# Expert layer in a two-layer transformer kernel: the last 96 inner columns of eight experts packed into six full chunks, with a new order of work

## The chip, the cores and the metric

The kernel runs on the eight cores of one Trainium2 chip, the same program on each, with no exchange between cores: each core takes one of the eight sequences of 512 tokens. The metric is the device time of the slowest core in microseconds, lower is better. Before the change the median of 3 runs was 332.15 us (332.84, 332.15 and 329.83).

A core has five engines that each work through their own list of instructions in order and wait for one another on semaphores: TensorE (PE, matrix products), VectorE (DVE), ScalarE (ACT), GpSimd (POOL) and SyncE (SP, which here does nothing but issue DMAs).

## The reference

Each core computes, for its 512 tokens of width 128, four blocks, each behind a layer norm and with a residual: a local attention of 16 heads of width 8 mixed with a pooled attention; a mixture of eight experts; a state-space layer; and two layers of windowed attention with a feed-forward part. The change is in the mixture of experts:

```python
H, I, E, TOP_K = 128, 352, 8, 2
logits = x @ router_w.T
probs = jax.nn.softmax(logits, axis=-1)
top_w, top_idx = jax.lax.top_k(probs, TOP_K)
w_te = jnp.einsum('tk,tke->te', top_w, one_hot(top_idx, E))
g = jnp.einsum('th,eih->tei', x, gate_w)
u = jnp.einsum('th,eih->tei', x, up_w)
h = jax.nn.silu(g) * u
y = jnp.einsum('tei,ehi,te->th', h, down_w, w_te)
```

All eight experts are computed densely for every token, with 352 inner columns each, and the two chosen ones are told apart by the weight `w_te` alone, which is zero for the other six.

## The kernel before, in words

**Halves.** The 512 tokens lie as four tiles of 128. From the experts on, the kernel works in two halves h = 0 and 1 of 256 tokens (`TH`), and the second half's experts run beside the first half's state-space layer and first windowed attention. The last two layers are cut the same way into four parts j = 0 to 3 (layer 0 half 0, layer 0 half 1, layer 1 half 0, layer 1 half 1).

**One chunk of an expert.** The inner width of 352 is cut into chunks of 128, 128 and 96 (`E_CHUNKS`), so there are 24 chunks in a half and 48 in all. For chunk c of half h:

- PE multiplies the gate weights (L1021) and the up weights (L1022) with the 256 token columns into one PSUM bank; two banks alternate. Everything is float32, so each product is two passes in the trace.
- ACT takes the tanh of half the gate part (L735) and copies the up part to SBUF (L736).
- DVE forms (tanh + 1) times gate (L1517), twice the SiLU. This, counted by `m_silu`, frees the PSUM bank.
- POOL multiplies it with the copied up part (L589) into `hid`, which has two slots as well.
- PE multiplies `hid` with the down weights (L1034), two tiles of tokens, into a sum over the three chunks of one expert.
- Behind every third chunk DVE adds the expert's sum to the residual x, times the token's weight for this expert (L1529), a scalar per token, since tokens lie along the partitions there.

**Router.** The logits come from PE (L1011); DVE ranks them and makes `w_te` (L1494 to L1509), with one exponential on ACT (L728).

**What sets the order.** Every engine's program is written out by going through numbered steps. A piece of work is placed at a step by a table entry (`CHUNK_AT`, `PAIR_AT`, `UNIT_AT` and so on, one entry per item) plus a lag for its stage. The numbers say nothing but who comes before whom on each engine; all else is semaphores.

**Around it.** In front of the experts lies the local attention (PE L929, L944, L959 and L962; DVE L1394 and L1395; ACT L691 and L700; POOL L507) with the pooled attention beside it (DVE L1404 to L1410, the exponential ACT L760, the transposes PE L1086, ACT L764, PE L1094). Behind it, each part j has projections (PE L1273, L1285), rope and norms on DVE (L1695, L1701, L1705, the small steps L1668 to L1679, and L1716), transposes (PE L1295), four windows of scores (L1170), and a feed-forward part (L1232 to L1252).

**SP** loads all weights in the first 50 us; later it only copies value rows within the chip (`vte<-vt`, L458 to L461) and stores the result, in order.

Of the kernel before, what the change touches and what calls it, by code (L numbers as in the profile page):

```python
# [10 lines left out]
F32 = mybir.dt.float32  # L11
# [24 lines left out]
E_CHUNKS = [(0, 128), (128, 128), (256, 96)]  # L36
NCH = NE * len(E_CHUNKS)

# [19 lines left out]
def build(nc, io, out):  # L58
    with ExitStack() as ctx:
# [146 lines left out]
        w_te = sb("w_te", [P, NT, NE])  # L206

# [26 lines left out]
        rqt, lat_ot, remote = vte[0:32, 0], vte[0:32, 1], vte[:, 2]  # L234

# [43 lines left out]
        def b4(i):  # L279
# [36 lines left out]
            "m_made", "m_tanh", "m_silu", "m_hid", "m_down", "m_added"))  # L316
        rope_ready, omega_made, turn_start, turn_made, turn_back, turn_turned = (sem(n) for n in (
# [20 lines left out]
        def at(j, name, n):  # L338
# [6 lines left out]
        START_AT, PAIRS_AT, POOLED_AT = -3579, 1697, 1697  # L345
        COLUMN_AT = [-1246, -1105, -969, -891, -476, -429, -275, -213]
        PAIR_AT = [1434, 1468, 1474, 1711, 1728, 1743, 1789, 1800, 1822, 1825, 1836, 1863, 1880, 1913, 1919,
                   1975, 1985, 1987, 2015, 2064, 2107, 2110, 2167, 2170, 2243, 2246, 2291, 2299, 2404, 2650,
                   2689, 2694]
        QUAD_AT = [1711, 1743, 1800, 1825, 1863, 1913, 1975, 1987, 2064, 2110, 2170, 2246, 2299, 2650, 2694,  # L350
                   2727]
        TAIL_AT = [2137, 2935]
        CHUNK_AT = [
# [4 lines left out]
        ]  # L358
        SSM_AT = [4123, 5102]
        UNIT_AT = [  # L360
            [4450, 4457, 4505, 4535],
            [6580, 6615, 6631, 6671],
            [6785, 6822, 6857, 6888],
            [7947, 8108, 8198, 8250],
        ]
        WINDOW_AT = [
            [4899, 4971, 5037, 5091],
            [6765, 6800, 6832, 6885],
            [7088, 7120, 7217, 7262],
            [10257, 10444, 10698, 10911],  # L370
        ]
        FF_AT = [6117, 7263, 8146, 13287]
        FIRST_STEP, END_STEP = -4618, 14362
# [67 lines left out]
        def _(sp):  # L441
# [20 lines left out]

            for j in range(4):
                even_values(j)
# [9 lines left out]
        def _(pool):  # L474
# [71 lines left out]
            def front(s):  # L546
                for _ in once(s, START_AT, 749):
# [6 lines left out]
                for k in placed(s, COLUMN_AT[0:7], -261):  # L554
                    turn_tables(k)
                for _ in once(s, PAIRS_AT, 44):
                    turn_tables(7)
                for _ in once(s, PAIRS_AT, 147):
                    turn_tables(8)
                for _ in once(s, PAIRS_AT, 203):  # L560
# [5 lines left out]
                for q in placed(s, QUAD_AT, 27):  # L566
                    weights_of_block(q)
                for _ in once(s, POOLED_AT, 359):
# [5 lines left out]
                for _ in once(s, PAIRS_AT, 381):  # L574
# [5 lines left out]
                for h in range(NH):  # L580
                    for _ in once(s, TAIL_AT[h], (398, 146)[h]):
                        inverse_deviation(1 + h, TT)
                    for c in placed(s, CHUNK_AT[h], (14, -12)[h]):

                        n, k = E_CHUNKS[c % 3][1], h * NCH + c
# [3 lines left out]
                        G.tensor_tensor(hid[0:n, k % 2, :], sil[0:n, k % 2, :], up[0:n, k % 2, :],  # L589
                                        ALU.mult).then_inc(m_hid, 1)  # L590
                for i in placed(s, [SSM_AT[0] + 16 * i for i in range(4)], -191):
# [50 lines left out]
            def rear(s):  # L642
                for h in range(NH):
                    for _ in once(s, SSM_AT[h], (-34, -389)[h]):
                        inverse_deviation_rear(0, h, s_var, h + 1, s_rstd)
                    for _ in once(s, SSM_AT[h], (58, 433)[h]):
                        skip_path(h)
                    for _ in once(s, SSM_AT[h], (184, 627)[h]):
                        inverse_deviation_rear(1, h, y_var, h + 1, y_rstd)
                for j in range(4):  # L650
                    for _ in once(s, FF_AT[j], (93, -155, 17, -675)[j]):
                        inverse_deviation_rear(2, j % 2, d["f_var"], j + 1, d["f_rstd"])
                    for _ in once(s, FF_AT[j], (-563, -190, -386, -883)[j]):
                        with_bias(j)
                    for i in placed(s, WINDOW_AT[j], (-164, -89, -38, 1098)[j]):
                        weights(j, i)
                    for u in placed(s, UNIT_AT[j], (-63, -267, -186, 677)[j]):
# [9 lines left out]
        def _(act):  # L667
# [41 lines left out]
            def tail(s, h):  # L709
                half = slice(h * TH, (h + 1) * TH)  # L710
                for _ in once(s, TAIL_AT[h], (80, -38)[h]):
# [3 lines left out]
                for _ in once(s, TAIL_AT[h], (98, 93)[h]):  # L715
# [3 lines left out]
                for _ in once(s, TAIL_AT[h], (408, 460)[h]):  # L719
# [4 lines left out]
            def experts(s, h):  # L724
                for _ in once(s, CHUNK_AT[h][0], (-51, -93)[h]):
# [3 lines left out]
                for c in placed(s, CHUNK_AT[h], (-5, 40)[h]):  # L729

                    n, k = E_CHUNKS[c % 3][1], h * NCH + c
# [3 lines left out]
                    A.activation(sil[0:n, k % 2, :], ps[0:n, k % 2, 0:TH], ACT.Tanh, scale=0.5)  # L735
                    A.copy(up[0:n, k % 2, :], ps[0:n, k % 2, TH:2 * TH]).then_inc(m_tanh, 1)  # L736

            def front(s):
                for _ in once(s, START_AT, -421):
# [1189 lines left out]
```

## Time and profile before

| | |
|---|---|
| median of 3 runs | 332.15 us |
| lowest, highest | 329.83, 332.84 us |
| the profiled execution | 330.02 us |
| its span, first to last instruction, slowest core | 328.0 us |
| spans of the eight cores | 324.3 to 328.0 us |
| mean granted TensorE clock of the cores | 0.869 to 0.880 |
| PE busy | 265.4 us (81%) |
| DVE busy | 202.2 us (62%) |
| ACT, POOL busy | 149.9 us (46%), 151.7 us (46%) |

The rows of the trace come from the slowest core, core 0, and one execution. Times in it are us from the start of the span. A timeline row gives start, duration (of all instructions merged in it), engine, line, operation, output and inputs, the count, and in brackets how long the engine had been idle before it and which instruction of which engine ended that. A granted clock of 1.00 is the 2.4 GHz level of TensorE, 0.50 the 1.2 GHz level.

### The profile page before, as it was taken

How to read it: one execution, taken by the hardware profiler on the slowest of the kernel's cores; microseconds unless marked ns; L12 is line 12 of the kernel's file. 1: busy time of each engine (PE TensorE's matmuls, PEld its weight loads, DVE VectorE, ACT ScalarE, POOL GpSimd, SP SyncE). 2: the span in 40 equal slices, each digit the busy share in tenths (PEclk: the TensorE clock that was granted, in tenths of full speed). 3: DMA queues.
4: the chain of work that ended last, by engine and by line, in shares of the span. 5: the costliest groups of instructions: out<-in, count | busy, mean ns of one | idle time of the engine just before them, and what ended most of it. 6: DMA issues, size and time to landing. Idle time of an engine off the chain costs nothing. (4 is left out here: it accounts for less than half of the span.)

```text
span 328.0 us, 5170 instructions; the slowest of 8 cores (324.3 to 328.0 us)
## 1 busy us (share of the span) xinstructions
PE 265.4 (81%) x1684; PEld 192.7 (59%) x1685; DVE 202.2 (62%) x599; ACT 149.9 (46%) x430; POOL 151.7 (46%) x241
## 2 busy tenths in 40 slices
PE   5896899977999998999977859667779897277744
PEld 1343676555788977887656645323668763166533
DVE  2589723586738548676896351999694449923222
ACT  1343534465544543546445606235575924146330
POOL 2898866654265588855534530423443324203120
PEclk9799555599599999999979996987799999858978
DMA  5379980000000000000000000201000001000000
GB/s 122 67 211 345 311 222 25 0 2 0 2 0 2 2 1 2 0 0 20 14 1 2 0 2 0 65 0 33 0 3 2 0 3 43 22 16 1 2 0 16
DMA packets 10699, 12.79 MB, mean 39 GB/s; under 512 B 4464, under 2 KB 8624, under 8 KB 10288
## 3 DMA queue, kind: packets, MB, share of 16 engines
q1 hardware_dynamic: 10672, 12.47, 13.5%
q8 instruction: 13, 0.21, 0.3%
q14 instruction: 14, 0.11, 0.1%
HBM read 10.63 MB, written 0.26 MB: 33 GB/s over the span
## 5 line engine op out<-in xcount | busy, mean ns | idle before, releaser
L589 POOL TENSOR_TENSOR low<-low,wqk 128x256 f32<-128x256 f32 (+1 forms) x48 | 35.1, 739 | 30.5 <-PE ps L1034 15.2
L618 POOL TENSOR_TENSOR qr<-rope_a,rope_b 128x512 f32<-128x512 f32 x16 | 20.5, 1280 | 38.2 <-DVE ss L1705 38.2
L625 POOL TENSOR_TENSOR rings<-rings,wmax 128x512 f32<-128x512 f32 x16 | 16.9, 1054 | 39.2 <-DVE wmax L1738 39.1
L735 ACT ACTIVATE low<-ps 128x256 f32<-128x256 f32 (+1 forms) x48 | 18.3, 382 | 33.8 <-PE ps L1022 21.8
L1517 DVE SCALAR_TENSOR_TENSOR low<-low,ps 128x256 f32<-128x256 f32 (+1 forms) x48 | 19.9, 417 | 21.6 <-ACT wqk L736 21.2
L1021 PE MATMUL ps<-xt,gate_w 128*128 128x256 f32 (+1 forms) x96 | 31.4, 411 | 1.7 <-DVE low L1517 1.7
L1034 PEld LDWEIGHTS ps<-down_w,low 128*128 128x128 f32 (+1 forms) x192 | 26.7, 191 | 9.2 <-POOL low L589 5.5
L1034 PE MATMUL ps<-down_w,low 128*128 128x128 f32 (+1 forms) x192 | 28.5, 279 | 3.6 <-POOL low L589 3.6
L507 POOL TENSOR_TENSOR rings<-rings,key_before 128x512 f32<-128x512 f32 x16 | 20.6, 1285 | 21.6 <-ACT rings L700 21.5
L1022 PE MATMUL ps<-xt,up_w 128*128 128x256 f32 (+1 forms) x96 | 30.1, 397 | 0.0
L827 ACT ACTIVATE rings<-ps,wmax 128x128 f32<-128x128 f32 x64 | 22.7, 376 | 10.7 <-DVE wmax L1731 10.6
L691 ACT ACTIVATE rings<-ps,maxes 128x128 f32<-128x128 f32 x64 | 19.5, 367 | 12.3 <-DVE maxes L1395 12.0
L1295 PE MATMUL ps<-ident,qr 128*128 128x128 f32 x64 | 13.2, 343 | 11.2 <-DVE qr L1716 9.5
L1285 PE MATMUL ps<-wqkv,ht 128*128 128x512 f32 x32 | 18.8, 673 | 3.5 <-DVE ss L1705 3.5
L1022 PEld LDWEIGHTS ps<-xt,up_w 128*128 128x128 f32 (+1 forms) x96 | 18.5, 193 | 3.9
L1170 PEld LDWEIGHTS ps<-room,q_bd 128*128 128x128 f32 x128 | 20.0, 224 | 0.9
L1170 PE MATMUL ps<-room,q_bd 128*128 128x128 f32 x128 | 19.7, 305 | 0.0
L1716 DVE TENSOR_TENSOR qr<-qr,nw 128x256 f32<-128x256 f32 x32 | 19.4, 628 | 0.3
L1295 PEld LDWEIGHTS ps<-ident,qr 128*128 128x128 f32 x64 | 9.0, 173 | 17.6 <-DVE qr L1716 16.4
L1394 DVE COPY_PREDICATED ps<-take_prev,ps 128x256 f32<-128x256 int32 x24 | 10.2, 424 | 14.9 <-PE ps L929 14.7
L1731 DVE TENSOR_REDUCE wmax<-ps 128x4 f32<-128x512 f32 x16 | 10.9, 686 | 12.6 <-PE ps L1170 12.6
L1021 PEld LDWEIGHTS ps<-xt,gate_w 128*128 128x128 f32 (+1 forms) x96 | 15.2, 189 | 4.8 <-DVE low L1517 3.3
(255 smaller groups left out, 613.0 us busy)
## 6 DMA issues: line engine op xcount, KB each, us to landing
down_w<-in_down_w SPq DMA_DIRECT2D x1, 1536.0 KB, 18.1
wqkv<-in_wqkv SPq DMA_DIRECT2D x2, 768.0 KB, 16.7
vte<-vt SPq DMA_DIRECT2D x12, 128.0 KB, 2.3
gate_w<-in_gate_w SPq DMA_DIRECT2D x1, 1408.0 KB, 12.0
up_w<-in_up_w SPq DMA_DIRECT2D x1, 1408.0 KB, 15.5
w<-in_w SPq DMA_DIRECT2D x2, 341.0 KB, 12.2
wqk<-in_wqk SPq DMA_DIRECT2D x1, 512.0 KB, 4.6
wo<-in_wo SPq DMA_DIRECT2D x2, 256.0 KB, 16.7
```

The costliest lines, as they stand in the source:

```text
L507: G.tensor_tensor(p_cur[:, q % 2], pt[:, q % 2], key_before[:].unsqueeze(1).to_broadcast([P, 4, P]), ALU.mult).then_inc(a_cur, 1)
L589: G.tensor_tensor(hid[0:n, k % 2, :], sil[0:n, k % 2, :], up[0:n, k % 2, :], ALU.mult).then_inc(m_hid, 1)
L618: G.tensor_tensor(qr[:, u, :], rope_a[u % 2][:], rope_b[u % 2][:], ALU.add).then_inc(d["rot"], 1)
L691: last = A.activation(prob[:, q % 2, first + a], ps[:, pair_bank(p), a * 2 * P + P:(a + 1) * 2 * P], ACT.Exp, bias=maxes[:, p % 4, a:a + 1])
L827: last = A.activation(probs[:, w % 4, n * P:(n + 1) * P], ps[:, score_bank(j, i), n * P:(n + 1) * P], ACT.Exp, bias=wmax[:, w % 4, n:n + 1 ...
L1021: T.matmul(ps[0:n, k % 2, 0:TH], gate_w[:, lo:lo + n], xt_h, start=True, stop=True)
L1022: T.matmul(ps[0:n, k % 2, TH:2 * TH], up_w[:, lo:lo + n], xt_h, start=True, stop=True).then_inc(m_made, 1)
L1034: last = T.matmul(ps[:, 2 + ge % 2, i * P:(i + 1) * P], hid[0:n, k % 2, i * P:(i + 1) * P], down_w[0:n, c, :], start=(c % 3 == 0 and i == ...
L1170: last = T.matmul(ps[:, bank_, n * P:(n + 1) * P], q_bd[:, n, w].rearrange("p h q -> p (h q)"), kt[:, n, first:first + P], start=False, st ...
L1295: last = T.transpose(ps[:, turned_bank(j), n * P:(n + 1) * P], qr[:, u, n * P:(n + 1) * P], ident[:])
L1517: V.scalar_tensor_tensor(sil[0:n, k % 2, :], sil[0:n, k % 2, :], 1.0, ps[0:n, k % 2, 0:TH], ALU.add, ALU.mult).then_inc(m_silu, 1)
L1716: last = V.tensor_tensor(q[:, a:a + 4], q[:, a:a + 4], nw[:, 1, 8 * u + a:8 * u + a + 4].unsqueeze(2) .to_broadcast([P, 4, W]), ALU.mult)
```

## The change

**Packing.** Of each expert, 256 inner columns stay as two whole chunks (0 to 15). The remaining 96 columns of the eight experts, 768 in all, are laid one behind another and cut into six chunks of 128 (16 to 21), so a half has 22 chunks and the kernel 44. The weights are stored in that order by the host function that lays them out. A packed chunk holds columns of two experts.

**Weights of the packed chunks.** One scalar per token no longer does, since a packed chunk's down product adds up two experts. So its columns are weighted before the down product. In `hid`'s layout the inner columns lie along the partitions and the tokens along the row, and the weight has to lie the same way: SP stores `w_te` to device memory with rows and columns swapped (two DMAs of 128 x 8 single elements per half), waits until they have landed, and reads each expert's row of 256 weights back, repeated over the partitions of its columns (twelve DMAs per half: 96, 64 or 32 partitions of 1 KB). They land in parts of `vt` and `vte` (`w_rest`).

**Per packed chunk.** ACT leaves out the copy of the up part. DVE multiplies the up part from PSUM with the spread weights into `up`, directly behind the SiLU step, and waits once per half for the twelve DMAs ahead of the first of these. All six packed chunks go into one sum, a ninth, that DVE adds to x without a scalar.

```diff
-E_CHUNKS = [(0, 128), (128, 128), (256, 96)]
-NCH = NE * len(E_CHUNKS)
+E_WHOLE = 256
+E_REST = FI - E_WHOLE
+N_WHOLE = NE * E_WHOLE // 128
+N_REST = NE * E_REST // 128
+NCH = N_WHOLE + N_REST
+N_SUMS = NE + 1
+LAST = [2 * e + 1 for e in range(NE)] + [NCH - 1]
...
+            def rest_weights(h):
+                sp.wait_ge(w_made, h + 1)
+                for i in range(TT):
+                    sp.dma_start(w_rows[h, :, i * P:(i + 1) * P].rearrange("e p -> p e"), w_te[:, TT * h + i],
+                                 allow_slow_non_contiguous=True).then_inc(w_stored, 16)
+                if h:
+                    sp.wait_ge(m_silu, NCH)
+                else:
+                    sp.wait_ge(rem_ready, 1)
+                sp.wait_ge(w_stored, 16 * TT * (h + 1))
+                for e, r, lo, hi in rest_pieces:
+                    sp.dma_start(w_rest[r][lo - P * r:hi - P * r], w_rows[h, e].partition_broadcast(hi - lo)
+                                 ).then_inc(w_spread[h], 16)
+            for h in range(NH):
+                rest_weights(h)
             for j in range(4):
                 even_values(j)
...
-                    A.activation(sil[0:n, k % 2, :], ps[0:n, k % 2, 0:TH], ACT.Tanh, scale=0.5)
-                    A.copy(up[0:n, k % 2, :], ps[0:n, k % 2, TH:2 * TH]).then_inc(m_tanh, 1)
+                    last = A.activation(sil[:, k % 2, :], ps[:, k % 2, 0:TH], ACT.Tanh, scale=0.5)
+                    if c < N_WHOLE:
+                        last = A.copy(up[:, k % 2, :], ps[:, k % 2, TH:2 * TH])
+                    last.then_inc(m_tanh, 1)
...
+                    if c == N_WHOLE:
+                        dve.wait_ge(w_spread[h], 16 * len(rest_pieces))
+                    if c >= N_WHOLE:
+                        last = V.tensor_tensor(up[:, k % 2, :], ps[:, k % 2, TH:2 * TH], w_rest[c - N_WHOLE], ALU.mult)
+                    last.then_inc(m_silu, 1)
...
-        START_AT, PAIRS_AT, POOLED_AT = -3579, 1697, 1697
+        START_AT, PAIRS_AT, POOLED_AT = -4941, 2246, 2163
```

**Order.** All tables and lags of the program are replaced (the last two lines of the diff stand for some 150). Three places matter here. In the rows below a name is what the instruction writes and reads; `low<-low,ps` on DVE is the SiLU step of a chunk, `wqk<-ps,vt` or `wqk<-ps,vte` the new multiplication by spread weights, `x<-ps,w_te,x` an expert's sum, `qr<-qr,nw` the norm of the rotated queries and keys, `rings<-...` the local attention, `ident,vt` the transposes of the pooled attention's probabilities.

On DVE at the end of the second half's experts, before (the last three chunks, each between norm steps):

```order
L1716 TENSOR_TENSOR qr<-qr,nw 128x256
L1675 TENSOR_TENSOR nw<-nw 128x16
L1677 SCALAR_TENSOR_TENSOR nw<-nw 128x16
L1679 SCALAR_TENSOR_TENSOR nw<-nw 128x16
L1517 SCALAR_TENSOR_TENSOR low<-low,ps 128x256
L1716 TENSOR_TENSOR qr<-qr,nw 128x256 x2
L1529 SCALAR_TENSOR_TENSOR x<-ps,w_te,x 128x128 x2
L1517 SCALAR_TENSOR_TENSOR low<-low,ps 128x256
L1716 TENSOR_TENSOR qr<-qr,nw 128x256 x2
L1517 SCALAR_TENSOR_TENSOR low<-low,ps 96x256
L1529 SCALAR_TENSOR_TENSOR x<-ps,w_te,x 128x128 x2
```

and now:

```order
L1762 TENSOR_TENSOR qr<-qr,nw 128x256 x4
L1551 SCALAR_TENSOR_TENSOR low<-low,ps 128x256
L1556 TENSOR_TENSOR wqk<-ps,vte 128x256
L1551 SCALAR_TENSOR_TENSOR low<-low,ps 128x256
L1556 TENSOR_TENSOR wqk<-ps,vte 128x256
L1574 TENSOR_TENSOR x<-ps,x 128x128 x2
L1649 BN_STATS stats_r<-x 128x6 x2
```

The last two chunks, with their new multiplications, now stand behind all norm steps of part 0. From the first rope step of part 0 to the last chunk there are eight SiLU steps on DVE both before and now, and six multiplications more; ahead of that rope step there are 40 chunks before and 36 now.

On PE in the front, at the first blocks of the local attention, before:

```order
L929 MATMUL ps<-qk 128x128 x4
L944 MATMUL ps<-ident,rings 128x128 x4
L929 MATMUL ps<-qk 128x128 x2
L944 MATMUL ps<-ident,rings 128x128 x4
L929 MATMUL ps<-qk 128x128 x4
L1086 MATMUL ps<-ident,vt 128x128 x8
```

and now:

```order
L963 MATMUL ps<-qk 128x128 x4
L978 MATMUL ps<-ident,rings 128x128 x4
L963 MATMUL ps<-qk 128x128 x2
L1120 MATMUL ps<-ident,vt 128x128 x8
L963 MATMUL ps<-qk 128x128 x2
L978 MATMUL ps<-ident,rings 128x128 x4
```

The pooled attention's eight transposes, which wait for the exponential on ACT alone, now stand ahead of the second block of the local attention, which waits for more.

On DVE in the middle of the rear, where part 1 ends and part 2 begins, before:

```order
L1695 TENSOR_TENSOR rope_a<-ps,rope_c 128x512
L1701 TENSOR_TENSOR rope_b<-ps,rope_s 128x8x32 x2
L1705 TENSOR_REDUCE ss<-room 128x8
L1716 TENSOR_TENSOR qr<-qr,nw 128x256 x2
L1695 TENSOR_TENSOR rope_a<-ps,rope_c 128x512
L1701 TENSOR_TENSOR rope_b<-ps,rope_s 128x8x32 x2
L1705 TENSOR_REDUCE ss<-room 128x8
L1716 TENSOR_TENSOR qr<-qr,nw 128x256 x2
```

and now:

```order
L1762 TENSOR_TENSOR qr<-qr,nw 128x256 x4
L1741 TENSOR_TENSOR rope_a<-ps,rope_c 128x512
L1747 TENSOR_TENSOR rope_b<-ps,rope_s 128x8x32 x2
L1751 TENSOR_REDUCE ss<-room 128x8
L1741 TENSOR_TENSOR rope_a<-ps,rope_c 128x512
L1747 TENSOR_TENSOR rope_b<-ps,rope_s 128x8x32 x2
L1751 TENSOR_REDUCE ss<-room 128x8
```

Part 1's norms now come ahead of part 2's rope. On PE, part 1's first query and key projection (L1285 before) now stands one place ahead of its first value projection (L1273 before). The second half's router weights are made on DVE behind two of the second half's SiLU steps (before: behind all of the first half's), those of the first half behind four (before: behind none).

## Rows read from the trace of the kernel before

**Rows 1.** page, 40 slices of the span: PE busy, granted clock, in tenths
```profile
PE   5896899977999998999977859667779897277744
PEclk9799555599599999999979996987799999858978
```

**Rows 2.** busy us of each engine by stage, granted clock, DMA share, GB/s
```profile
0.00:34.00 34.00, 24.54 (x89) 11.44 (x91) 22.76 (x66) 13.09 (x24) 23.36 (x84) 0.91 0.66 189
34.00:66.00 32.00, 31.48 (x196) 21.63 (x196) 14.09 (x34) 14.15 (x42) 23.01 (x26) 0.50 0.45 133
66.00:84.50 18.50, 14.56 (x147) 10.03 (x145) 14.85 (x43) 10.81 (x34) 7.71 (x8) 0.95 0.00 1
84.50:150.90 66.40, 64.20 (x402) 54.20 (x402) 41.30 (x127) 31.39 (x96) 41.98 (x63) 0.96 0.00 1
150.90:173.60 22.70, 19.74 (x98) 14.52 (x96) 20.86 (x62) 11.02 (x26) 11.73 (x13) 0.92 0.05 13
173.60:328.00 154.40, 110.88 (x762) 80.93 (x760) 88.38 (x269) 69.41 (x213) 43.96 (x49) 0.88 0.05 11
```

**Rows 3.** timeline, experts on PE: start, us, engine, line, operation, count
```profile
105.57 0.59 PE L1021 MATMUL ps<-xt,gate_w 128*96 128x256 f32 x2
106.00 0.59 PE L1022 MATMUL ps<-xt,up_w 128*96 128x256 f32 x2
107.30 1.05 PE L1034 MATMUL ps<-down_w,low 128*128 128x128 f32 x8
108.19 0.60 PE L1021 MATMUL ps<-xt,gate_w 128*128 128x256 f32 x2
```

**Rows 4.** timeline, PE: long idles in the expert stretch, a slower matmul
```profile
126.31 0.70 PE L1021 MATMUL ps<-xt,gate_w 128*128 128x256 f32 x2 [0.96 <-DVE low L1517]
...
166.63 0.71 PE L1034 MATMUL ps<-down_w,low 96*128 96x128 f32 x4 [2.09 <-POOL low L589]
168.56 1.06 PE L1022 MATMUL ps<-xt,up_w 128*128 128x256 f32 x2
```

**Rows 5.** groups by line and form, DVE: count | busy us, mean ns
```profile
L1517 DVE SCALAR_TENSOR_TENSOR low<-low,ps 128x256 f32<-128x256 f32 x32 | 13.3, 418 | 15.1 <-ACT wqk L736 14.9
L1529 DVE SCALAR_TENSOR_TENSOR x<-ps,w_te,x 128x128 f32<-128x128 f32 x32 | 9.6, 342 | 3.4 <-PE ps L1034 3.4
L1465 DVE TENSOR_TENSOR x<-ps,xr 128x256 f32<-128x256 f32 x2 | 0.8, 418 | 0.2 <-PE ps L988 0.2
```

**Rows 6.** timeline, DVE: gate steps of chunks 3 and 16; a pair
```profile
93.03 0.42 DVE L1517 SCALAR_TENSOR_TENSOR low<-low,ps 128x256 f32<-128x256 f32 x1 [0.45 <-ACT wqk L736]
...
113.92 0.42 DVE L1517 SCALAR_TENSOR_TENSOR low<-low,ps 128x256 f32<-128x256 f32 x1 [0.76 <-ACT wqk L736]
...
160.10 0.74 DVE L1517 SCALAR_TENSOR_TENSOR low<-low,ps 128x256 f32<-128x256 f32 x2
```

**Rows 7.** DMA: the queue; a copy with its landing; an issue on SP
```profile
q1 hardware_dynamic: 10672, 12.47, 13.5%
vte<-vt SPq DMA_DIRECT2D x12, 128.0 KB, 2.3
42.55 0.43 SPq L448 DMA_DIRECT2D win_mask<-in_win_mask  x1
```

**Rows 8.** timeline, front: an exponential on ACT, and PE's longest idle
```profile
31.75 1.06 ACT L760 ACTIVATE vt<-vt 128x1024 f32<-128x1024 f32 x1 [3.62 <-DVE vt L1410]
...
33.94 1.09 PE L944 MATMUL ps<-ident,rings 128*128 128x128 f32 x4 [3.85 <-ACT rings L700]
```

**Rows 9.** timeline, rear, part 1: two projections on PE, first rope step
```profile
202.47 1.02 PE L1273 MATMUL ps<-wqkv,ht 128*128 128x512 f32 x2
203.33 1.02 PE L1285 MATMUL ps<-wqkv,ht 128*128 128x512 f32 x2
...
205.02 0.69 DVE L1695 TENSOR_TENSOR rope_a<-ps,rope_c 128x512 f32<-128x512 f32 x1 [1.01 <-ACT room L799]
```

More of the change, by code:

```diff
@@ L546, in front @@
             def front(s):
-                for _ in once(s, START_AT, 749):
+                for _ in once(s, START_AT, 1141):
                     inverse_deviation(0, NT)
@@ L966, in tail @@
                 b = 4 * h
-                for _ in once(s, TAIL_AT[h], (-57, -121)[h]):
+                for _ in once(s, TAIL_AT[h], (-184, -224)[h]):
                     pe.wait_ge(a_out, TT * (h + 1))
@@ L976, in tail @@
                     last.then_inc(a_back, 1)
[L977 removed]
+                for _ in once(s, TAIL_AT[h], (40, 52)[h]):
                     pe.wait_ge(mixed_ready, h + 1)
@@ L1081, in front @@
                     last.then_inc(l_scores, 1)
-                for _ in once(s, POOLED_AT, 91):
+                for _ in once(s, POOLED_AT, -28):
                     pe.wait_ge(l_probs, 1)
@@ L1088, in front @@
                     last.then_inc(l_turned, 1)
-                for _ in once(s, POOLED_AT, 115):
+                for _ in once(s, POOLED_AT, 40):
                     pe.wait_ge(l_pt, 1)
@@ L1096, in front @@
                     last.then_inc(l_out, 1)
-                for _ in once(s, POOLED_AT, 144):
+                for _ in once(s, POOLED_AT, 161):
                     pe.wait_ge(l_norm, 1)
@@ L1102, in front @@
                     last.then_inc(l_back, 1)
-                for _ in once(s, POOLED_AT, 226):
+                for _ in once(s, POOLED_AT, 187):
                     pe.wait_ge(l_ot, 1)
@@ L1109, in front @@
                     last.then_inc(l_remote, 1)
-                for _ in once(s, CHUNK_AT[0][0], -332):
+                for _ in once(s, CHUNK_AT[0][0], -293):
                     pe.wait_ge(turn_made, 1)
@@ L1122, in ssm @@
                 for h in range(NH):
-                    for _ in once(s, SSM_AT[h], (87, -144)[h]):
+                    for _ in once(s, SSM_AT[h], (65, -120)[h]):
                         pe.wait_ge(s_xn, h + 1)
@@ L1130, in ssm @@
                         last.then_inc(s_made, 1)
-                    for _ in once(s, SSM_AT[h], (139, -39)[h]):
+                    for _ in once(s, SSM_AT[h], (73, 9)[h]):
                         if h == 0:
@@ L1345, in turn_rows @@
             def turn_rows(s):
-                for _ in once(s, CHUNK_AT[0][0], -307):
+                for _ in once(s, CHUNK_AT[0][0], -558):
                     dve.wait_ge(turn_back, 1)
@@ L1537, in front @@
                     moments(0, x_in, NT)
-                for _ in once(s, START_AT, 375):
+                for _ in once(s, START_AT, 699):
                     normalise(0, x_in, xn, NT)
@@ L1583, in front @@
                         .then_inc(l_norm, 1)
-                for _ in once(s, POOLED_AT, 247):
+                for _ in once(s, POOLED_AT, 138):
                     dve.wait_ge(l_remote, 1)
```

318 lines of the change are left out of this document (165 added, 153 removed), and 8 rows, old and new, of the table CHUNK_AT.

## The prediction, made before the changed kernel ran

> **What bounds the kernel now.** I read the slices of the page first. PE is busy for nine tenths and more in nine of the ten slices 11 to 20 (82 to 164 us), where the experts lie, and its granted clock is half in slices 5 to 8 although it is busy in them [rows 1]. So I cut the span into stages [rows 2]. From 34 to 66 us PE is busy for 31.48 of 32.00 us at a granted clock of 0.50: the local attention at half speed. From 84.5 to 150.9 us, 40 of the 48 expert chunks, it is busy for 64.20 of 66.40 us at 0.96, while DVE has 41.30. From 150.9 to 173.6 us, the last eight chunks beside part 0's rope and norms, the order turns: DVE 20.86 of 22.70 us, PE 19.74. Behind that PE has 110.88 of 154.40 us and no engine is full; chains between engines set the pace there.
>
> Then the timeline of PE inside the experts. Six products of two chunks start at 105.57 and the next chunk's at 108.19 [rows 3]: 0.43 us each for gate and up and 0.445 for a chunk's down product, 1.31 us a chunk, back to back. The chunk of 96 columns takes the same 0.43 as one of 128: the token columns set the time, not the width of the weights. The idles of PE in the stretch are few; the longest is 2.09 us at 164.5, and behind it a product takes 1.06 us instead of 0.59 [rows 4].
>
> The durations come from the profiled execution, which took 330.02 us: a span of 328.0 and 2.0 around it. The median of the runs is 332.15, so 2.1 above it. I sum against 330.02 and carry the difference over.
>
> **Four chunks fewer on PE.** 4 x 1.31 = 5.2 us [rows 3], all ahead of part 0's first rope step (36 chunks instead of 40 stand before it), where PE is full [rows 2]. No cover is lost: DVE has room of 25 us there, so the first half's six new multiplications (0.42 us each, by the nearest form, a product of PSUM and SBUF of 128 x 256 [rows 5]) and the sums (18 pairs instead of 16) cost nothing. Term: -5.2. It could be as little as 0, if a chain rather than PE sets the pace, and no more than 5.2 in this stage. I take it whole, since PE idles for only 2.2 us of the 66.4.
>
> **ACT and POOL.** Four chunks and twelve copies fewer on ACT, four products fewer on POOL: nothing, as both are about half busy there [rows 2]. A packed chunk's way through its PSUM bank is not longer: one copy less on ACT, one multiplication more on DVE, of about one length.
>
> **Six multiplications in the DVE-bound end.** In the last stretch DVE has eight SiLU steps and as many sums before and now, and six multiplications more. Two such steps merged take 0.74 us [rows 6], 0.37 each: 6 x 0.37 = +2.2. Between 0 (they fit into DVE's 1.84 us of idle and what is over is covered) and +2.5 (6 x 0.418 [rows 5]). I take 2.2, as the last two chunks now stand behind all of part 0's norm steps, and a second half's state-space layer and the scores wait for them.
>
> **The front.** The pooled transposes wait for the exponential, which ends at 32.81; the block that stood there before them started at 33.94, behind an idle of 3.85 us [rows 8]. PE can start 1.1 us sooner and then has nothing to wait for in a stage that it fills [rows 2]. Term: -1.1, between 0 and -1.1 as far as this idle goes. Below that lies what the clock might do, a rival.
>
> **The rear.** Part 1's first rope step began on DVE at 205.02 behind an idle of 1.01 us, and its projection on PE at 203.33, after a value projection at 202.47 [rows 9]. The two have changed places: 0.86 us sooner, at the head of a stretch that DVE fills. Term: -0.9. The other swaps (part 1's norms ahead of part 2's rope, the last part's rope ahead of a feed-forward norm) bring one chain forward and push another back by as much; I put them at 0, and give them +-2, twice the idle of that row.
>
> **The weights' way.** From the half's `w_te` to the wait on DVE there lie thirteen chunks; in the trace the gate steps of chunks 3 and 16 are 113.92 - 93.03 = 20.9 us apart [rows 6]. In that time SP issues two stores, they land, SP issues twelve copies, and they land. Lower bound: 14 issues of 0.43 us and two landings of 2.3 [rows 7], 10.6 us. The trace has no DMA of single elements. The queue's 10672 packets took 13.5% of 16 x 328 us, 66 ns each, with 1.2 KB in a mean one; 2048 elements on 16 engines at that price are 8.5 us, together 19.1. If an issue also grows with its count (1024 elements instead of 128 rows, eight times 0.43 us, for two stores 6 us more) and the 768 rows of the copies add 3.2: upper bound 28.4 us. I take 15 us, between the lower bound and the mean packet's, as an element is smaller than the mean packet. It is ahead of 20.9 us: term 0, upper end +7.5. In the second half there are fourteen chunks and more work between them; the value copies queued behind on SP come 15 us later at least. The Trainium skill (page "DMA: Bandwidth & Descriptors", rules for kernel authors) says that a strided last dimension lowers to one descriptor per element and should be rearranged; by that count each store has 1024 of them, as I have counted, and a core that waits at once would pay for them all. No row here shows such a store.
>
> **Sum.** -5.2 + 2.2 - 1.1 - 0.9 = -5.0: 325.0 against the profile's 330.02, and 332.15 - 5.0 = 327.1 against the median. **I forecast 327 us**, with a range of its own of 324.5 to 329.5.
>
> **Rivals.**
>
> *The weights come late (slower).* With the chain of the upper bound DVE stands at the first packed chunk of the first half for 7.5 us. The next gate products wait for DVE to free the banks, so PE stands about 5.5 us after its two banks and some down products are used up. Behind an idle of 3.85 us the trace shows a clock of 0.50 for the 32 us that follow [rows 2, 8], behind one of 2.09 us products of 1.06 instead of 0.59 [rows 4]; between those, some 12 us at half clock cost 6 us. 327 + 5.5 + 6 = 338.5. It ends slower than before from a lateness of about 3 us on, a chain of 24 us. For it: 0.43 us an issue and 66 ns a packet are the trace's own. Against it: small packets should be cheaper. Chance 0.13.
>
> *DVE keeps what PE gives.* If the chain through DVE sets the pace from the start of the second half on, with its 61% and more of busy time, only the first half's two chunks (2.6 us) and the front's 1.1 count, and the multiplications' 2.2 come on top: -1.5 to -2, 330. For it: 20.86 of 22.70 us in the last stretch [rows 2], and the wait of 0.96 us for DVE at 126.3 [rows 4]. Against it: PE's 64.20 of 66.40. Chance 0.21.
>
> *The clock or the order gives more.* If the shorter idle in the front (2.7 us instead of 3.85) lets the clock fall later or rise sooner, each 10 us at 1.00 instead of 0.50 give 5 us; the same if the 2.09 us of idle at 164.5 go, and its slow products. With 5 us of either: 322. For it: 32 us of PE's work run at half clock [rows 2]. Against: an idle of 2.09 us still lowered it [rows 4]. Chance 0.20. The Trainium skill (page "TensorE: Matmul & The Clock Gate", part 1) says the clock falls to half when PE has been idle and comes back when it has been busy; by that rule alone the stage of 32 busy us at 0.50 would last little more than half as long. This trace disagrees: busy for 31.48 of 32.00 us, and 0.50 all along.
>
> *The new order costs.* The swaps that I put at 0 delay a chain by some 8 us: about 335. Chance 0.04. That the change does not do what it says is no rival: 44 chunks stand in the order of PE.
>
> **How the numbers follow.** Forecast 0.42, with 330 at 0.21, 322 at 0.20, 338.5 at 0.13, 335 at 0.04. The range is 320.5 to 333.5: it takes in 322 and 330 with their spread and leaves out the late weights and the costly order, 0.17. About 1%, 3.3 us, is what a measurement tells from no change, so faster means under 328.8. Of the forecast's 0.42, 0.37 lie under it, with 0.20 of the third rival and 0.02 of the second: faster 0.59. Same: 0.05 + 0.19 + 0.02 = 0.26. Slower: 0.13 + 0.02 = 0.15.
>
> **What would show it.** The chunk term: chunks still 1.31 us apart on PE, and part 0's first rope step 5 to 7 us sooner than 150.9. The DVE term: from that step to the last multiplication about 24.8 us, PE idle where it waits for POOL or DVE. The front: PE starts again near 32.9, and the clock's rise near 65. The weights: the stores' landing and the last copy's, and the idle of DVE ahead of the first `wqk<-ps,vt`; over 1 us there and the way of the weights was mis-sized. The rear: as long as 154.4 us from the last chunk on, less one. The prediction is wrong if DVE's first packed chunk waits for DMA, if PE's idle in the stretch up to the rope step grows by more than 2 us, or if the rear's length changes by more than 2 us.

## The result: slower by 3.7%, outside the range

The changed kernel takes 345.39 us (median of 4 runs, 341.8 to 347.75), the kernel before 331.01 beside it (329.83 to 332.84). The ratio is 1.0368, with a 95% interval of 1.0298 to 1.0437: 14 us slower by the medians, where 5 us faster was forecast and the range ended at 333.5. Medians take in all runs, while the ratios here and below leave out those in which the cores of one die ran slower as a whole, so the two can differ by a few us (by this ratio the loss is 12).

**The cores no longer keep together.** Before, their spans lay between 324.3 and 328.0 us. The spans and mean clocks of the changed kernel's cores, in the profiled execution of 345.41 us:

```profile
core 0: 326.9 us, clock 0.881
core 1: 333.6 us, clock 0.858
core 2: 343.5 us, clock 0.851
core 3: 332.3 us, clock 0.866
core 4: 338.6 us, clock 0.848
core 5: 330.3 us, clock 0.867
core 6: 333.5 us, clock 0.856
core 7: 340.7 us, clock 0.860
```

All cores run the same program, and the time is that of the slowest. So I read core 2 (the slowest) and core 0 (the fastest) by the stages of [rows 2], cut at each core's own marks: first gate product, first rope step, last multiplication, end. Columns as in [rows 2]; first core 2, then core 0:

```profile
66.00:84.50 18.50, 15.81 (x126) 10.53 (x125) 12.96 (x33) 7.99 (x24) 6.01 (x6) 0.61 0.00 1
86.10:169.00 82.90, 65.11 (x376) 54.11 (x376) 43.30 (x134) 27.29 (x82) 39.27 (x60) 0.89 0.13 20
169.00:193.20 24.20, 19.15 (x91) 14.33 (x89) 21.47 (x68) 9.02 (x20) 10.87 (x12) 0.93 0.05 12
193.20:343.50 150.30, 105.49 (x761) 77.41 (x760) 85.53 (x270) 69.83 (x214) 43.76 (x49) 0.90 0.05 11
...
79.90:151.30 71.40, 61.02 (x381) 51.56 (x381) 42.87 (x135) 27.46 (x83) 39.83 (x60) 0.95 0.10 13
```

From the first gate product to the first rope step core 2 takes 82.90 us and core 0 71.40, where the kernel before took 66.40 with four more chunks [rows 2]. The loss is there; the last stretch (forecast: 24.8) and the rear (forecast: about 153.5) are not longer than forecast. PE is busy for only 65.11 of the 82.90.

**What DVE and PE wait for in it.** The timeline of core 2: SP's issues with the weights (start, us in issue, count), then DVE and PE at the first packed chunk of the first half, with the idle before in brackets:

```profile
97.01 1.01 SPq L480 DMA_DIRECT2D w_rows<-w_te  x2
118.07 5.20 SPq L490 DMA_DIRECT2D vt<-w_rows  x8
123.32 2.51 SPq L490 DMA_DIRECT2D vte<-w_rows  x4
```

```profile
128.06 0.42 DVE L1556 TENSOR_TENSOR wqk<-ps,vt 128x256 f32<-128x256 f32 x1 [6.31 <-DMA vte<-w_rows]
...
128.54 0.80 PE L1054 MATMUL ps<-xt,gate_w 128*128 128x256 f32 x1 [6.35 <-DVE wqk L1556]
```

The two stores are issued at 97.01, and SP can issue the first copy only at 118.07: 21.1 us, for which the prediction's lower bound had 2.3. Over the cores this took 11.6 to 21.1 us, median 15.8. From the first store to the first multiplication it is 31.1 us on core 2 and 26.3 on core 0, against an estimate of 15. DVE stands for 6.31 us and PE for 6.35.

The stores' packets themselves were quick. Packets of core 2 from 97 to 103 us, and from 103 to 117:

```profile
DMA packets 2014, 0.01 MB, mean 1 GB/s; under 512 B 2014, under 2 KB 2014, under 8 KB 2014
...
DMA packets 68, 0.02 MB, mean 1 GB/s; under 512 B 66, under 2 KB 66, under 8 KB 66
```

Nearly all 2048 elements were through the queue in 6 us; then it was almost empty for 14 us, without a single packet after 110 us, while the semaphore that counts the landed stores was still short.

**What else waits.** The list of waits of core 2, 60 to 200 us (engine, tile, line, what ended the wait: us in total, times, longest), shows waits that no engine of the core ended ("remote"). Before, there are none of these on any core; in the changed kernel six of the eight cores have them, and cores 0 and 6 have none. Under it the same for core 4:

```profile
ACT low L767 <- remote: 8.8, 3, 4.5
DVE wqk L1556 <- DMA vte<-w_rows: 6.3, 1, 6.3
POOL low L621 <- remote: 5.4, 1, 5.4
DVE xr L1696 <- remote: 4.0, 1, 4.0
...
ACT low L767 <- remote: 13.0, 2, 7.2
POOL low L621 <- remote: 6.6, 1, 6.6
DVE xr L1696 <- remote: 5.2, 1, 5.2
```

The queues that fetch instructions changed too. Their rows (kind: packets, MB, share of 16 engines in 2 us) of core 2, first of before at 132 to 134 us, then of after at 150 to 152:

```profile
q8 instruction: 1, 0.02, 3.8%
...
q8 instruction: 1, 0.02, 23.7%
```

One packet took 3.8% of 32 us, 1.2 us, before, and 23.7%, 7.6 us, 6 to 8 us behind the issue of the second half's stores. So there were three theories. A: the element stores disturb the whole core. B: only the late weights cost. C: the new order costs.

### The profile page after: what moved, and what is told of

It is laid out like the page before. It is cut to its first block and busy times, and to the rows that moved or that the text cites. A ratio compares the mean times of both kernels' runs of the same rounds, so it can differ in the third digit from the quotient of the medians.

```text
span 343.5 us, 5122 instructions; the slowest of 8 cores (326.9 to 343.5 us)
## 1 busy us (share of the span) xinstructions
PE 264.9 (77%) x1653; PEld 191.9 (56%) x1653; DVE 203.0 (59%) x611; ACT 145.1 (42%) x410; POOL 147.4 (43%) x237
## 3 DMA queue, kind: packets, MB, share of 16 engines
q1 hardware_dynamic: 16752, 13.93, 15.1%
## 5 line engine op out<-in xcount | busy, mean ns | idle before, releaser
L621 POOL TENSOR_TENSOR low<-low,wqk 128x256 f32<-128x256 f32 x44 | 31.9, 732 | 51.5 <-DVE low L1551 19.6
L1054 PE MATMUL ps<-xt,gate_w 128*128 128x256 f32 x88 | 30.9, 436 | 14.3 <-DVE wqk L1556 7.2
L767 ACT ACTIVATE low<-ps 128x256 f32<-128x256 f32 x44 | 16.9, 384 | 53.3 <-PE ps L1055 35.1
L1551 DVE SCALAR_TENSOR_TENSOR low<-low,ps 128x256 f32<-128x256 f32 x44 | 18.2, 417 | 25.9 <-ACT wqk L769 18.9
L1068 PE MATMUL ps<-down_w,low 128*128 128x128 f32 x176 | 27.6, 288 | 5.0 <-POOL low L621 4.8
L1068 PEld LDWEIGHTS ps<-down_w,low 128*128 128x128 f32 x176 | 25.9, 201 | 8.9 <-POOL low L621 6.6
L1055 PE MATMUL ps<-xt,up_w 128*128 128x256 f32 x88 | 29.0, 414 | 0.0
L1054 PEld LDWEIGHTS ps<-xt,gate_w 128*128 128x128 f32 x88 | 15.8, 212 | 19.8 <-DVE wqk L1556 9.1
L1055 PEld LDWEIGHTS ps<-xt,up_w 128*128 128x128 f32 x88 | 18.6, 212 | 3.1
L963 PE MATMUL ps<-qk 32*128 32x256 f32 (+1 forms) x64 | 17.5, 417 | 2.7 <-ACT rings L723 2.7
L963 PEld LDWEIGHTS ps<-qk 32*128 32x128 f32 x64 | 11.6, 265 | 10.5 <-ACT rings L723 5.3
```

The source lines that it names most:

```text
L621: G.tensor_tensor(hid[:, k % 2, :], sil[:, k % 2, :], up[:, k % 2, :], ALU.mult).then_inc(m_hid, 1)
L963: last = T.matmul(ps[:, bank_, o:(a + 1) * 2 * P], qk[slot, t, qb * P:(qb + 1) * P].bitcast(F32R), qk[slot, 4 + t, first:(qb + 1) * P].bit ...
L1054: T.matmul(ps[:, k % 2, 0:TH], gate_w[:, lo:lo + P], xt_h, start=True, stop=True)
L1055: T.matmul(ps[:, k % 2, TH:2 * TH], up_w[:, lo:lo + P], xt_h, start=True, stop=True).then_inc(m_made, 1)
L1068: last = T.matmul(ps[:, 2 + ge % 2, i * P:(i + 1) * P], hid[:, k % 2, i * P:(i + 1) * P], down_w[:, c, :], start=(first and i == 0), stop= ...
L1551: last = V.scalar_tensor_tensor(sil[:, k % 2, :], sil[:, k % 2, :], 1.0, ps[:, k % 2, 0:TH], ALU.add, ALU.mult)
```

## The experiments

Times are medians, ratios those to the kernel before on the same chip, with their 95% intervals.

**1. The element stores alone, in the kernel before.**

```diff
+            for h in range(NH):
+                sp.wait_ge(w_made, h + 1)
+                for i in range(TT):
+                    sp.dma_start(w_rows[h, :, i * P:(i + 1) * P].rearrange("e p -> p e"), w_te[:, TT * h + i], ...)
```

> The kernel before, with only the four element stores of the change added (two per half, 1024 single 4-byte elements each, issued by SP once the half's weights are made); nobody waits for them until the very end, and there are no packed chunks, no copies of weights back and no new order. Theory A (the element stores disturb the core beyond their own landing: the instruction fetches of the changed kernel's trace took up to 10 us while the stores were in flight, and DVE, ACT and POOL stood up to 7 us without a releaser among the engines): the same stalls of 3 to 7 us show here after each store, and the time is 3 to 10 us above the kernel before. Theory B (only the lateness of the weights costs, through DVE's wait): nothing waits, so no difference, within 1%. Theory C (the new order costs): no difference.

345.19 us, ratio 1.0456 (1.0381 to 1.0531). Four DMAs of 4 KB, which nobody waits for, cost 14 us, more than the 3 to 10 that theory A had expected. B and C expected nothing: the stores disturb the core by themselves, as A says. That the engines stand for instructions is not shown by it. The waits of core 0, and the instruction packet of core 1 at 144 to 146 us (9.9 us long):

```profile
POOL low L597 <- remote: 5.7, 1, 5.7
ACT low L743 <- remote: 5.5, 1, 5.5
DVE x L1538 <- remote: 5.3, 1, 5.3
ACT loc_t L715 <- remote: 3.5, 1, 3.5
...
q8 instruction: 1, 0.02, 31.0%
```

**2. The change with the weights turned on DVE before they are stored.** 64 rows of 128 bytes a half instead of 2048 elements.

```diff
+                    V.transpose(w_turn[:, TT * h:TT * h + TT], w_te[:, TT * h:TT * h + TT]).then_inc(w_made, 1)
-                    sp.dma_start(w_rows[h, :, i * P:(i + 1) * P].rearrange("e p -> p e"), w_te[:, TT * h + i], ...)
+                    sp.dma_start(w_rows[h].rearrange("e (i q j) -> q e i j", i=TT, q=4)[q],
+                                 w_turn[32 * q:32 * q + NE, TT * h:TT * h + TT]).then_inc(w_stored, 16)
```

> The changed kernel, in its own order, with the stores alone made another way: DVE turns the 128 x 64 weights of a half (padded to 32 columns a tile) in blocks of 32 x 32, and SP stores 64 rows of 128 bytes with four issues instead of 2048 single elements with two. Theories A and B (the stores are the cost, by their lateness with or without the fetches): the stores land in about 2.5 us, DVE does not wait at the first packed chunk, and the time is that of the forecast, 326 to 329, 5 us under the kernel before. Theory A adds that no engine stands for an instruction fetch any more. Theory C (the new order costs): DVE's wait for DMA goes, but the time stays above the kernel before, 335 or more.

328.10 us, ratio 0.9908 (0.9869 to 0.9948): 17 us under the changed kernel, 1.1 from the forecast, and 0.9% under the kernel before, with the whole interval under 1. The waits of DVE for DMA and all "remote" waits are gone. SP on core 2:

```profile
97.79 3.00 SPq L481 DMA_DIRECT2D w_rows<-w_turn  x4
101.95 4.86 SPq L491 DMA_DIRECT2D vt<-w_rows  x8
106.85 2.81 SPq L491 DMA_DIRECT2D vte<-w_rows  x4
```

4.2 us from the first store to the first copy, and with 2.5 us to land 14.4 us in all: the 15 of the prediction, for stores of another kind than the change has.

**3 and 4. Old order.** The packed chunks in all tables and lags of the kernel before, two of 24 chunk places of a half left out: with element stores, and with turned weights.

```diff
-            [2685, 2717, 2748, 2763, 2804, 2837, 2843, 2895, 2909, 2952, 2971, 3015, 3024, 3056,
-             3057, 3095, 3107, 3168, 3172, 3935, 3944, 3953, 3975, 3977],
+            [2685, 2717, 2748, 2763, 2804, 2837, 2843, 2895, 2952, 2971, 3015, 3024, 3056, 3057, 3095, 3168,
+             3172, 3935, 3944, 3953, 3975, 3977],
```

> The packed chunks with their element stores, but in the order of the kernel before: all its tables and lags, with two of a half's 24 chunk places left out. Theories A and B (the stores): as slow as the changed kernel, 338 to 346, with DVE waiting for the weights and the cores far apart. Theory C (the new order costs): 327 to 331, near or under the kernel before.

> The packed chunks in the order of the kernel before, and the stores as 128-byte rows of turned weights: neither the element stores nor the new order. All theories: under the kernel before, by the four chunks less the multiplications, 327 to 330. Against the run with the new order and the same stores it prices the new order by itself: theories A and B, the new order is worth 1 to 3 us (this kernel the slower one); theory C, the new order costs 5 us or more (this kernel the faster one).

342.70 us, ratio 1.0339 (1.0265 to 1.0413); and 332.99, ratio 1.0020 (0.9977 to 1.0063), 3 us above what was expected. Theory C falls: the stores cost 3.2% in the old order and 4.6% in the new. But the new order is worth 1.1% of the time, and without it the packing gives nothing. The stretch up to the rope step, of before on core 3 (at full clock), and of the fourth run on core 0:

```profile
86.00:151.50 65.50, 62.14 (x403) 52.35 (x402) 41.44 (x128) 31.37 (x96) 41.92 (x63) 1.00 0.00 1
...
86.00:154.40 68.40, 61.81 (x385) 51.24 (x385) 44.74 (x139) 29.29 (x86) 40.39 (x61) 1.00 0.10 24
```

PE's idle there grows from 3.4 to 6.6 us.

**5. Turned weights, and zeros where PE stood in the front.** On six cores of run 2 (as in the changed kernel) the clock fell to 0.50 for 15 to 18 us, from about 70 us on. PE on core 2 of run 2, just before:

```profile
69.85 0.50 PE L964 MATMUL ps<-qk 32*128 32x256 f32 x2 [1.24 <-ACT rings L724]
70.65 0.69 PE L964 MATMUL ps<-qk 32*128 32x256 f32 x2 [0.30 <-ACT rings L724]
72.47 0.61 PE L994 MATMUL ps<-rings,v_step 128*9 128x128 f32 x8 [1.12 <-POOL rings L540]
```

```diff
+FILL = {24: 4, 25: 1}
+                if p in FILL:
+                    full_array_work(0, FILL[p])
+                if q == 10:
+                    full_array_work(0, 3)
```

> The run with turned weights, and eight products of zeros (128 x 512 in bf16, into a free bank) where its PE stands in the local attention: four ahead of pair 24, one ahead of pair 25, three ahead of the values of block 10. In that run six of eight cores had idles of 1.24, 0.30 and 1.03 us there (69 to 72 us) and then a granted clock of 0.50 for 15 to 18 us, and spans of 323 to 326; two cores (1 and 6) had neither and spans of 315 to 317. If those idles are what lowers the clock, the fall goes on all cores, the first gate product starts near 81 to 82 on all, and the slowest core ends near 317 to 319: about 320 us, 3% under the kernel before. If the clock falls for another reason (or a little later, at the idle of 0.8 near 85 us), the time is within 1.5 us of the 328.1 of that run; a cost of the products themselves is at most 8 x 0.43 us where the clock is low.

324.57 us (7 runs, 318.67 to 328.50), against 331.51 for the kernel before, whose lowest run is 329.06: the best of all kernels here, about 2% under it, though 4 us above the 320 that were expected. No ratio with an interval is on record for it; all seven runs lie under the lowest of the kernel before. In the profiled execution (318.67) no core's clock falls there, and the spans are 312.7 to 316.7. Core 2 of run 2 and core 3 of this run:

```profile
66.00:84.50 18.50, 15.60 (x124) 10.32 (x125) 13.43 (x34) 8.49 (x25) 6.43 (x7) 0.63 0.00 1
...
66.00:84.50 18.50, 16.50 (x167) 10.41 (x165) 15.76 (x45) 10.64 (x33) 7.23 (x7) 1.00 0.00 1
81.60:143.20 61.60, 58.01 (x376) 49.33 (x376) 42.93 (x135) 27.33 (x82) 39.67 (x60) 1.00 0.12 27
```

In the other six runs the slowest core took 321.7 to 326.5, so some cores still lost time; where, no trace shows. The fill removes most of the idles and, in that execution, the fall; that it does so every time is not shown.

**6. Turned weights, and the element stores once more behind the copies, into a tensor that nobody reads.**

```diff
+                for i in range(TT):
+                    sp.dma_start(w_dummy[h, :, i * P:(i + 1) * P].rearrange("e p -> p e"), w_te[:, TT * h + i, 0:NE], ...)
```

> The run with turned weights, and behind the twelve copies of each half the two element stores of the changed kernel once more, into a tensor that nobody reads and nobody waits for until the end. It has the disturbance of the element stores without the lateness of the weights. Theory A (the stores delay instruction fetches, and that costs the most): 338 to 345, with engines standing 3 to 7 us without a releaser. Theory B (the lateness costs the most): 328 to 330.

334.40 us, ratio 1.0103 (1.0040 to 1.0165): 6.3 us above run 2, under the expectation of A and over that of B. And not in the way expected: no core has a "remote" wait, although an instruction packet of core 7 took 6.1 us (at 106 to 108 us; on cores 1 and 2, 1.8 at most). So a long instruction packet need not make an engine stand. The copies, issued from 100.2 to 107.4 us on core 1, landed late beside the element stores:

```profile
121.51 0.42 DVE L1564 TENSOR_TENSOR wqk<-ps,vt 128x256 f32<-128x256 f32 x1 [6.32 <-DMA vte<-w_rows]
```

So the stores hold up other transfers that are under way, and this run doesn't price the other waits alone.

**7 and 8. What makes such a store dear.** The stores of experiment 1, with each element in 64 bytes of its own; and the same bytes as 256 rows of 32.

```diff
-        w_rows = nc.dram_tensor("w_rows", [NH, NE, TH], F32, kind="Internal").ap()
+        w_rows = nc.dram_tensor("w_rows", [NH, NE, TH, 16], F32, kind="Internal").ap()
```

```diff
-                    sp.dma_start(w_rows[h, :, i * P:(i + 1) * P].rearrange("e p -> p e"), w_te[:, TT * h + i], ...)
+                    flat = w_rows[h].rearrange("e t -> (e t)").rearrange("(i p k) -> i p k", i=TT, k=NE)
+                    sp.dma_start(flat[i], w_te[:, TT * h + i]).then_inc(w_stored, 16)
```

> The kernel before with element stores nobody waits for, as in the first experiment, but each 4-byte element goes into a 64-byte block of its own (the same 2048 packets a half, and their bytes 16 times as far apart). If the cost is the number of packets, it is as large as there: 340 to 347. If the cost is many small writes into the same short stretch of memory (four-byte writes that have to be merged one behind another), it shrinks: 331 to 337.

> The kernel before with the same weights stored unturned, as 256 rows of 32 bytes a half instead of 2048 elements of 4 bytes, at the same moment, nobody waiting. The bytes are the same. If the number of packets sets the cost, it falls to about an eighth of the 14 us of the first experiment, 1 to 3 us: 331 to 335. If the bytes or the moment of the stores set it, it stays near 345.

330.77 us, ratio 0.9974 (0.9929 to 1.0020), and 331.55, ratio 0.9962 (0.9917 to 1.0007): both free. Run 7 moves the same 14859 packets as experiment 1, so the number of packets is not the cost. Single elements side by side in memory are dear, and 256 rows in the same 8 KB are not. Why that is so, no run shows.

**9. Late weights without element stores.** Run 2, with the first half's copies held back.

```diff
                     sp.wait_ge(rem_ready, 1)
+                    sp.wait_ge(m_silu, 14)
```

> The run with turned weights, whose twelve copies of the first half are held back on SP until DVE has done the half's fourteenth SiLU step (near 111 us instead of 101): the weights come as late as in the changed kernel, without any element store. DVE should stand at the first packed chunk for 5 to 7 us, as there. The prediction priced such a wait at 5.5 us of PE and 6 us of lower clock. If the lateness is the cost of the changed kernel: 338 or more. If the stores' disturbance is: 331 to 336, of which the wait alone is 5 and a few us are clock.

337.16 us, 9.1 above run 2 (no ratio with an interval is on record). The copies start 15.3 us behind the first store on all cores but one (15.1), and DVE stands for 4.5 to 5.6 us at the first packed chunk. PE on core 2, and its stretch from the first gate product to the first rope step, of this run and then of run 2:

```profile
123.33 1.22 PE L1056 MATMUL ps<-xt,gate_w 128*128 128x256 f32 x2 [5.68 <-DVE wqk L1560]
86.70:158.30 71.60, 62.66 (x376) 52.85 (x376) 43.71 (x136) 27.46 (x82) 39.46 (x60) 0.92 0.09 23
...
86.60:150.40 63.80, 60.20 (x376) 50.65 (x376) 43.59 (x136) 27.52 (x82) 39.30 (x60) 0.96 0.10 26
```

The stretch is 7.8 us longer there: 5.3 us more of PE's idle and 2.5 us more of busy time, at a lower clock. On the mean of the cores it is 6.8 us longer than in run 2, and in the changed kernel 12.5: the lateness alone is about half of the loss, and the other half comes from what else the stores disturb. The 9.1 us overstate it, as the two longest cores of this execution (4 and 5) had a granted clock of 0.81 and 0.78 from 178 to 323 us, far behind the late weights, where the others had 0.89 to 0.91; the longest of the other six is 333.1, 7 us above run 2's longest.

**10 and 11. The changed kernel with far elements.** 64 bytes apart as in run 7, and 16.

```diff
+        w_rows = nc.dram_tensor("w_rows", [NH, NE, TH, 4], F32, kind="Internal").ap()
-                    sp.dma_start(..., w_rows[h, e].partition_broadcast(hi - lo)
+                    sp.dma_start(..., x_flat[h, e].partition_broadcast(hi - lo)
```

> The changed kernel with its element stores (2048 a half, same order of issue, same waits), but each 4-byte element into a 64-byte block of its own; the twelve copies have the same shape and read constant rows of x instead, so the output is not the reference's. The run with far elements beside the kernel before cost nothing. If distance alone makes the stores cheap, they land within 4 to 8 us of their issue instead of 12 to 21, no fetch is delayed, and the time is that of the turned weights, 327 to 331. If the number of packets makes them late all the same, SP issues the copies 10 us or more after the stores and the time is 335 or more.

> The same with each element in a block of 16 bytes, so that four of them share 64 bytes. If writes that share 64 bytes are merged one after another, a part of the cost is back: landing after 6 to 15 us, 331 to 342. If only direct neighbours matter, as the run before: 327 to 331.

331.03 us, ratio 0.9958 (0.9906 to 1.0009), and 330.75, ratio 0.9982 (0.9935 to 1.0029). Both lose the changed kernel's excess; of the part that I had expected back at 16 bytes, only the landing shows something. As the copies read x here, the pair differs from the changed kernel in their source too; run 7, without any copies, says that the distance of the elements is what counts. From the first store to the first copy it took 3.7 to 7.1 us over the cores at 64 bytes (median 4.3), 4.8 to 9.7 at 16 bytes (6.1), and 11.6 to 21.1 at 4 bytes (15.8). SP on core 2 of run 11:

```profile
94.63 1.00 SPq L482 DMA_DIRECT2D w_rows<-w_te  x2
100.06 4.84 SPq L492 DMA_DIRECT2D vt<-in_x  x8
```

**12. Half the dose.** Experiment 1 with the first half's stores alone.

```diff
-            for h in range(NH):
+            for h in range(1):
```

> The kernel before with the element stores of the first half alone, nobody waiting (the first experiment has those of both halves, and 14 us). If each half's stores cost alike, 336 to 340. If the second half's stores (beside the state-space layer) or the first half's (beside the experts alone) carry most of it, it comes out near 345 or near 332.

343.11 us, ratio 1.0128 (1.0017 to 1.0238): by the ratio, which rests on two of the four runs, 4 us. Which half's stores cost more stays open. By the ratios, which follow the slowest core, it is the second half's (the first half's alone cost 1.3%, all four 4.6%); by the mean span of the eight cores in the profiled executions it is the first half's (326.6 before, 331.0 here, 333.4 in experiment 1). On core 0 ACT stood for 6.66 us and DVE for 7.37, both up to about 100 us, with no instruction packet between 92 and 108 us. So a long instruction packet is seen beside some of these waits and not beside others (and in run 6 without a wait): that they are waits for instructions is argued, not shown.

## Why the prediction was wrong

Means over the eight cores of one profiled execution each, in us: to the first gate product, from it to the first rope step, from that to the start of the last multiplication (before: of the last SiLU step), and to the end; then the longest span.

| kernel | first gate | to rope | to last mult. | to end | longest |
|---|---|---|---|---|---|
| before | 86.0 | 66.1 | 22.2 | 152.2 | 328.0 |
| changed | 84.2 | 75.8 | 23.6 | 151.4 | 343.5 |
| 2, turned | 84.2 | 63.3 | 23.1 | 151.7 | 326.1 |
| 4, old order, turned | 85.3 | 69.1 | 21.7 | 151.7 | 329.2 |
| 5, filled | 80.9 | 61.7 | 23.0 | 149.5 | 316.7 |
| 9, late | 84.7 | 70.1 | 23.0 | 152.8 | 334.9 |

- **The weights' way: the step that failed.** It put the term at 0, from a chain of 15 us, "as an element is smaller than the mean packet". The chain took 26.3 to 28.3 us on seven cores and 31.1 on core 2, which is beyond the upper bound of 28.4 too; the guess of 15 was 11 to 16 us short, and DVE stood for up to 7.3 us. The landing of the stores was priced by packets (66 ns each) and a copy's 2.3 us; from the first store to the first copy it took 11.6 to 21.1 us, though nearly all packets were through in 6. The term was also bounded for the weights alone; what the stores do to other transfers and engines, about half of the loss, was in no bound. The Trainium skill (page "DMA: Bandwidth & Descriptors", rules for kernel authors) advises against a strided last dimension, one descriptor for each element; the trace has them, 2048 a half. Its specifications add that transfers below 512 bytes are done by reading, modifying and writing back. No run here shows how such a write is done. By it alone every store here would be dear, and runs 7, 8, 10 and 11 are not: only the single elements side by side cost.
- **The rival of late weights** had the right place and sign, and half of its price held. It had 5.5 us of PE's idle and 6 of clock, 338.5. Run 9 has the late weights alone: PE idle for 4.5 to 5.7 us, and about 2 for the clock, which was 0.57 for 7 us on core 2 and not 0.50 for 12. That its median of 337.2 comes so close to 338.5 is in part luck, as the low clock of cores 4 and 5 in the rear adds to it. Its chance of 0.13 was low: what stood against it was a guess that small packets are cheap, and no row. "DVE's first packed chunk waits for DMA" was named as what would prove the prediction wrong.
- **Four chunks fewer (-5.2).** Run 2 shows it without the disturbance: -2.8 up to the rope step. By its gate products PE issues 37 chunks before it and had 40; the 36 of the prediction were counted on DVE. 3 x 1.31 = 3.9. At full clock it is 3.8 (65.5 on core 3 before, 61.7 in run 5). The pace was right, the place of the fourth chunk was not.
- **Six multiplications (+2.2).** +0.9, as the fourth chunk leaves this stretch: 2.2 - 1.3. For both terms -3.0 was forecast. At full clock they give -3.0 (-3.8, and +0.8 in run 5), so the two errors cancel there; in run 2, part of which runs at half clock, -1.9.
- **The front (-1.1).** PE's idle fell from 3.85 to 2.69 us, as forecast, and the mean first gate product came 1.8 sooner. What was not foreseen: the clock rises sooner, PE then stands for ACT and POOL, and six cores fall back to half clock. The kernel before lost as much there, only later and differently on each core. The 0.95 of [rows 2] for 66 to 84.5 us is core 0, whose own fall is in slice 11 of [rows 1], which the prediction did not read; the mean of the eight cores there is 0.79 before and 0.67 in run 2, and from 34 to 92 us 0.62 and 0.63. Run 5 gives a mean of 3.3 us back. The rival "the clock or the order gives more", 322, is what comes near once the idles are filled (324.6).
- **The rear (-0.9).** 0.8 shorter in the changed kernel, 0.5 in run 2. But run 4, in the old order, has the same 151.7 as run 2: no run shows that the swapped projections gave it, so that the term came out near is luck.
- **The new order** was thought to be worth 2.0 us in front and rear, and nothing in the experts. It is worth about 3.7 (1.1%): runs 2 and 4 differ by 1.1 us up to the first gate product, by 5.8 between gate and rope, and by 1.4 the other way up to the last multiplication. That the packed chunks alone gain nothing in the old order (run 4) stood in no case.

The means of run 2 sum to -4.3 against before (forecast: -5.0). Its median is 3.3 us under, as the time follows the slowest core.

## What to carry to other kernels

Don't store single elements side by side in memory: turn them on chip first, or store rows, or set them 16 bytes or more apart; four such stores of 4 KB cost 14 us with nobody waiting for them. Price a new kind of DMA by its completion, not by its packets, and give an operation that the trace has never shown a wide upper end, for what it does to others as well. When a stage that ran at half clock gets faster, look for the idle that this opens on PE, since it can send the clock down again.

## What the hardware showed unexpectedly

- A DMA of 1024 neighbouring 4-byte elements completes long after its last packet: 2014 of the packets of two such DMAs within 6 us, the last before 110 us, their completion at 118.07, 21.1 us after the first issue (core 2). With a spacing of 16 bytes the median over the cores falls from 15.8 to 6.1 us, with 64 bytes to 4.3.
- While such writes complete, other transfers of the core can be slow: instruction packets of 7.6 and 9.9 us instead of 1.2, and copies of which most landed 9 to 14.5 us after their issue (run 6, core 1) instead of 2.5.
- DVE, ACT and POOL then stand for up to 7 us with no releaser on the core, differently on each core, and on two of eight not at all. The time of the slowest of eight takes the worst of it: the mean span of the changed kernel is 334.9, the longest 343.5.
- Idles of 1.24, 0.30 and 1.12 us on PE within 3 us (core 2 of run 2), and of 0.51 and 1.32 on core 7, were followed by a clock of 0.50 for 15 to 18 us; on the two cores with a single idle of 1.32 us there, it did not fall.
